# Linear attention: q projected with channels on the partitions, k and v in one product, statistics and norms of the next sequence moved

### Which function is being tuned?

```python
def attention(x, Wq, Wk, Wv, Wf, Wg1, Wg2, ln_w, Wo):     # x is layer-normed
    q = silu(x @ Wq.T).reshape(b, n, H, HD)
    k = silu(x @ Wk.T).reshape(b, n, H, HD)
    v = silu(x @ Wv.T).reshape(b, n, H, HD)
    f = log_sigmoid(x @ Wf.T)                             # one decay per head
    k = k / maximum(norm(k, axis=-1, keepdims=True), EPS_NORM)
    # step by step:  S = exp(f) * S + k v^T ;  o = q S
    o = simple_gla(q, k, v, f).reshape(b, n, d)
    o = o * sigmoid(x @ Wg1.T @ Wg2.T)
    xc = o - mean(o, axis=-1, keepdims=True)
    o = xc / sqrt(mean(xc * xc, axis=-1, keepdims=True) + EPS_LN) * ln_w
    return o @ Wo.T
x = x + attention(layernorm(x), ...)
```

### Which lines change?

q is projected with the weights as the stationary operand, so that it comes out with channels on the partitions: four products of 128 channels x 512 positions for a sequence, two ahead of chunk 0 and two ahead of chunk 6 of `project`. `qT` then holds the whole sequence, and q is neither turned nor copied. k and v come from one product 512 wide, the gate has a bank for itself. The squares of k are summed in three steps and not in two. The statistics of the next sequence's rows are taken over chunks 0 to 5 of `project` instead of at chunk 6, its first four norms are put between the score products of chunk 0 instead of ahead of them, and the first transposes later in chunk 0. At the start of the layer, norms and transposes of the first sequence come before the wait for the weights, and the semaphores are started by four engines in turn instead of by SyncE alone.

```diff
@@ -76,8 +76,10 @@
 
     def start(self):
 
-        for s in self.ordinary:
-            self.nc.sync.sem_inc(s, 1)
+        nc = self.nc
+        engines = (nc.sync, nc.scalar, nc.vector, nc.tensor)
+        for n, s in enumerate(self.ordinary):
+            engines[n % len(engines)].sem_inc(s, 1)
         if self.ordinary:
             self.nc.all_engine_barrier()
 
...
@@ -1341,7 +1343,7 @@
         gz, ftv = small_rows[0:48, :], small_rows[64:80, :]
         th = [m.sb(f"th{j}", [P, HALF]) for j in range(2)]
         tv = m.sb("tv", [P, 2, D])
-        qh = m.sb("qh", [P, C * H, HD])
+        qT = m.sb("qT", [P, 2, S])
...
@@ -1355,7 +1357,6 @@
         RF = 3
         Fr = [m.sb(f"Fr{j}", [P, H, P]) for j in range(RF)]
         held = [len(range(j, C, RF)) for j in range(RF)]
-        qT = [m.sb(f"qT{j}", [P, 2, P]) for j in range(3)]
...
@@ -1369,6 +1370,7 @@
         xmean, xrs = g.mean[:, 0:C], g.rstd[:, 0:C]
         xdm, xve, xy = (g.mean[:, C * k:C * (k + 1)] for k in (1, 2, 3))
         oT = tv[:, :, :].rearrange("p a b -> p (a b)")
+        tq = oT
...
         for c in range(C):
-            project0 += [f"qk{c}", f"vg{c}"]
-            project1 += [f"qk{c}", f"vg{c}"]
+            qs = {0: ["q0", "q1"], 6: ["q2", "q3"]}.get(c, [])
+            project0 += qs + [f"kv{c}", f"gt{c}"]
+            project1 += qs + [f"kv{c}", f"gt{c}"]
             if 1 <= c < 1 + len(output):
                 project1 += output[c - 1]
         wide = range(8)
-        early = {0: ["x0"], 1: ["x1"], 2: ["x2"], 3: ["x3"], 4: ["g1"], 5: ["zf"], 6: ["FT0"]}
-        late = {2: ["g0"], 6: ["FT1"]}
+        early = {1: ["x1"], 2: ["x2"], 3: ["x3"], 4: ["g1"], 5: ["zf"], 6: ["FT0"]}
+        late = {0: ["x0"], 2: ["g0"], 6: ["FT1"]}
...
@@ -1545,34 +1548,41 @@
 
                 def turn(b, key, c):
 
-                    pe.wait_ge(e_q.sem, e_q.after(b, c))
                     pe.wait_ge(e_k.sem, e_k.after(b, c))
                     pe.wait_ge(*banks.emptied(key, f"T{c}"))
                     bank = banks.of(key, f"T{c}")
-                    for n, t in enumerate((qh, kh)):
-                        for q in range(2):
-                            src = t[:, c * H + 8 * q:c * H + 8 * (q + 1), :].rearrange("p a b -> p (a b)")
-                            last = nc.tensor.transpose(bank[:, (2 * n + q) * P:(2 * n + q + 1) * P], src, g.ident[:, :])
+                    for q in range(2):
+                        src = kh[:, c * H + 8 * q:c * H + 8 * (q + 1), :].rearrange("p a b -> p (a b)")
+                        last = nc.tensor.transpose(bank[:, q * P:(q + 1) * P], src, g.ident[:, :])
                     last.then_inc(banks.full_sem(key, f"T{c}"), 1)
 
                 def project(b, key, more):
+
+                    def q_turned(n):
+                        pe.wait_ge(e_xT.sem, e_xT.after(b, 3))
+                        pe.wait_ge(*banks.emptied(key, f"q{n}"))
+                        bank = banks.of(key, f"q{n}")
+                        for k in range(DC):
+                            last = nc.tensor.matmul(bank[:, :], Wqkv[:, k, n % 2 * P:(n % 2 + 1) * P], xnT[:, k, n // 2 * HALF:(n // 2 + 1) * HALF],
+                                                    start=(k == 0), stop=(k == DC - 1))
+                        last.then_inc(banks.full_sem(key, f"q{n}"), 1)
 
                     for c in range(C):
                         pe.wait_ge(e_xT.sem, e_xT.after(b, c // 2))
-                        pe.wait_ge(*banks.emptied(key, f"qk{c}"))
-                        bank = banks.of(key, f"qk{c}")
+                        if c in (0, 6):
+                            q_turned(c // 3)
+                            q_turned(c // 3 + 1)
+                        pe.wait_ge(*banks.emptied(key, f"kv{c}"))
+                        bank = banks.of(key, f"kv{c}")
                         for k in range(DC):
-                            last = nc.tensor.matmul(bank[:, :], xnT[:, k, c * P:(c + 1) * P], Wqkv[:, k, 0:2 * D],
+                            last = nc.tensor.matmul(bank[:, :], xnT[:, k, c * P:(c + 1) * P], Wqkv[:, k, D:3 * D],
                                                     start=(k == 0), stop=(k == DC - 1))
-                        last.then_inc(banks.full_sem(key, f"qk{c}"), 1)
-                        pe.wait_ge(*banks.emptied(key, f"vg{c}"))
-                        bank = banks.of(key, f"vg{c}")
-                        for k in range(DC):
-                            nc.tensor.matmul(bank[:, 0:D], xnT[:, k, c * P:(c + 1) * P], Wqkv[:, k, 2 * D:3 * D],
-                                             start=(k == 0), stop=(k == DC - 1))
+                        last.then_inc(banks.full_sem(key, f"kv{c}"), 1)
+                        pe.wait_ge(*banks.emptied(key, f"gt{c}"))
+                        bank = banks.of(key, f"gt{c}")
                         pe.wait_ge(e_g1.sem, e_g1.after(b, c // 4))
-                        last = nc.tensor.matmul(bank[:, D:2 * D], gz[0:HD, c * P:(c + 1) * P], Wg2T[:, :], start=True, stop=True)
-                        last.then_inc(banks.full_sem(key, f"vg{c}"), 1)
+                        last = nc.tensor.matmul(bank[:, 0:D], gz[0:HD, c * P:(c + 1) * P], Wg2T[:, :], start=True, stop=True)
+                        last.then_inc(banks.full_sem(key, f"gt{c}"), 1)
                         if key is not None:
...
@@ -1613,7 +1623,7 @@
                         bank = banks.of(key, f"i{c}")
                         pe.wait_ge(e_st.sem, e_st.after(b, c))
                         for q in range(2):
-                            last = nc.tensor.matmul(bank[:, q * P:(q + 1) * P], qT[c % 3][:, q, :],
+                            last = nc.tensor.matmul(bank[:, q * P:(q + 1) * P], qT[:, q, c * P:(c + 1) * P],
                                                     St[c % 2][:, 8 * q:8 * (q + 1), :].rearrange("p a b -> p (a b)"), start=True, stop=True)
                         last.then_inc(banks.full_sem(key, f"i{c}"), 1)
...
@@ -1629,19 +1639,20 @@
                     for c in range(C):
                         if c + 1 < C:
                             turn(b, key, c + 1)
-                        pe.wait_ge(e_qT.sem, e_qT.after(b, c))
+                        if c == 0:
+                            pe.wait_ge(e_q.sem, e_q.after(b, 3))
                         pe.wait_ge(e_kT.sem, e_kT.after(b, c))
                         for r in range(HG):
                             pe.wait_ge(*banks.emptied(key, f"S{c}{r}"))
                         for u in range(G):
                             for r in range(HG):
                                 bank, rows = banks.of(key, f"S{c}{r}"), slice(HP * r, HP * (r + 1))
-                                last = nc.tensor.matmul(bank[:, u * P:(u + 1) * P], kT[c % 3][rows, u % 2, u // 2, :], qT[c % 3][rows, u // 2, :],
...
@@ -1664,7 +1675,9 @@
                                                         v2[:, c * D + q * P:c * D + (q + 1) * P], start=True, stop=True)
                             last.then_inc(banks.full_sem(key, f"U{c}"), 1)
                         if key is not Banks.LAST:
-                            if c == 2:
+                            if c == 0:
+                                turn_x(b + 1, key, 0)
...
 
                 def first():
 
-                    pe.wait_ge(s_w, 16 * len(loads) + 1)
-                    pe.wait_ge(s_pre, 2)
                     for jp in range(4):
                         turn_x(0, None, jp)
+                    pe.wait_ge(s_w, 16 * len(loads) + 1)
                     for h in range(2):
                         narrow(0, None, h)
                     turn_z(0, None)
                     for h in range(2):
                         sum_f(0, None, h)
+                    pe.wait_ge(s_pre, 2)
 
                 def last():
 
...
@@ -1771,13 +1784,11 @@
                     bank = banks.of(key, f"T{c}")
                     if c >= 3:
                         a.wait_ge(*banks.filled(key, f"i{c - 3}"))
-                    a.activation(qT[c % 3][:, :, :], bank[:, 0:2 * P].rearrange("p (g t) -> p g t", g=2), ACT.Copy).then_inc(e_qT.sem, 1)
                     for e in range(2):
-                        ins = a.activation(kT[c % 3][:, e, :, :], bank[:, 2 * P:4 * P].rearrange("p (g t) -> p g t", g=2), ACT.Identity,
+                        ins = a.activation(kT[c % 3][:, e, :, :], bank[:, 0:2 * P].rearrange("p (g t) -> p g t", g=2), ACT.Identity,
                                            scale=pair[:, e:e + 1])
                     ins.then_inc(e_kT.sem, 1)
                     a.wait_ge(e_kT.sem, e_kT.after(b, c))
-                    a.wait_ge(e_qT.sem, e_qT.after(b, c))
                     a.sem_inc(banks.free_sem(key, f"T{c}"), 1)
 
...
@@ -1785,20 +1796,27 @@
                     a.wait_ge(e_og.sem, e_og.before(b))
                     if key is not None:
                         root_of_o(b - 1)
+                    def gate_q(n):
+                        a.wait_ge(*banks.filled(key, f"q{n}"))
+                        if n:
```

(144 more changed lines are left out.)

3 lines of the change are left out of this document (1 added, 2 removed).

### Where does the old version spend its time?

One profiled execution on the slowest core, in us unless ns is written; L12 is line 12 of the kernel. 1 busy time (PEld: TensorE's weight loads), 2 busy tenths in 40 slices (PEclk: granted clock), 3 DMA queues, 4 the chain that ended last, 5 costly groups with the idle time before them and its releaser, 6 DMA issues. The chain is left out here.

```text
span 3381.6 us, 48410 instructions
## 1 busy us (share of the span) xinstructions
PE 2812.2 (83%) x16340; PEld 2035.0 (60%) x16340; DVE 1764.0 (52%) x2690; ACT 1729.3 (51%) x3845; POOL 1596.2 (47%) x1408
## 2 busy tenths in 40 slices
PE   4888888888875499999957887888788629999998
PEld 2444444444443388888845555555555418888887
DVE  7999999999995111111016666666666621111110
ACT  4888888888865311111116567655766651111111
POOL 4889988988864311111105455544564360111111
PEclk8999999999996699999978898888888759999999
DMA  4663222222215611123012344234422371321110
GB/s 145 176 178 104 70 69 76 70 69 75 70 63 202 215 72 71 71 72 125 16 52 104 110 128 152 82 96 126 152 82 85 129 248 74 111 88 71 71 71 16
DMA packets 162067, 343.07 MB, mean 101 GB/s; under 512 B 16711, under 2 KB 110346, under 8 KB 153632
## 3 DMA queue, kind: packets, MB, share of 16 engines
q1 hardware_dynamic: 142656, 289.09, 26.0%
q0 software_dynamic: 17920, 50.50, 4.3%
q10 hardware_dynamic: 1248, 0.31, 0.0%
HBM read 228.92 MB, written 115.12 MB: 102 GB/s over the span
## 5 line engine op out<-in xcount | busy, mean ns | idle before, releaser
L611 POOL TENSOR_TENSOR ssm_hh<-ssm_hh,ssm_crep 128x1024 f32<-128x1024 f32 x256 | 605.0, 2366 | 124.1 <-DVE ssm_hh L772 119.3
L772 DVE TENSOR_TENSOR_SCAN ssm_hh<-ssm_Ad,ssm_slot 128x1024 f32<-128x1024 f32 x256 | 584.1, 2282 | 20.6 <-DVE ssm_slot L766 0.5
L349 PE MATMUL ssm_yps<-ssm_hh,ssm_diag 128*128 128x512 f32 x1024 | 503.4, 596 | 12.6 <-POOL ssm_hh L611 12.4
L485 ACT ACTIVATE ssm_vT<-ssm_xn,ssm_BT 128x256 f32<-128x256 f32 x960 | 407.7, 496 | 0.0
L339 PEld LDWEIGHTS ssm_slot<-g_ident,ssm_vT 128*128 128x128 f32 x2048 | 231.2, 142 | 291.9 <-DVE ssm_hh L772 145.5
L339 PE MATMUL ssm_slot<-g_ident,ssm_vT 128*128 128x128 f32 x2048 | 298.5, 280 | 90.7 <-DVE ssm_hh L772 59.5
L475 ACT ACTIVATE ssm_Ad<-ssm_delta,ssm_negA 128x1024 f32<-128x1024 f32 x256 | 293.8, 1148 | 136.7 <-DVE ssm_hh L772 128.5
L1894 POOL TENSOR_TENSOR gla_Fr<-gla_Fr,gla_later 128x512 f32<-128x512 f32 x256 | 320.1, 1282 | 86.4 <-DMA gla_Fr<-gla_frow 86.2
L1158 ACT ACTIVATE f1e_h<-f1e_psH 128x512 f32<-128x512 f32 x160 | 95.5, 597 | 492.2 <-PE f1e_psH L1126 492.2
L1158 ACT ACTIVATE f2e_h<-f2e_psH 128x512 f32<-128x512 f32 x160 | 95.5, 597 | 491.9 <-PE f2e_psH L1126 491.9
L766 DVE SCALAR_TENSOR_TENSOR ssm_slot<-ssm_Ad,ssm_slot 128x1024 f32<-128x1024 f32 x256 | 309.5, 1209 | 25.9 <-PE ssm_slot L339 21.5
(11 more groups left out here) (324 smaller groups left out, 4454.1 us busy)
## 6 DMA issues: line engine op xcount, KB each, us to landing
ssm_crep<-ssm_crows SPq DMA_DIRECT2D x128, 512.0 KB, 3.7
gla_Fr<-gla_frow SPq DMA_DIRECT2D x64, 1024.0 KB, 4.6
slots<-g_zero SPq DMA_DIRECT2D x54, 771.0 KB, 10.3
f1e_rows<-slots SPq DMA_DIRECT2D x40, 514.0 KB, 10.1
f2e_rows<-slots SPq DMA_DIRECT2D x40, 514.0 KB, 10.2
f1w<-in_W SPq DMA_DIRECT2D x16, 1024.0 KB, 7.9
f2w<-in_W SPq DMA_DIRECT2D x16, 1024.0 KB, 7.8
g_xres<-in_x SPq DMA_DIRECT2D x8, 1024.0 KB, 11.7
```

The lines of the kernel that those rows point to most:

```text
L349: last = nc.tensor.matmul(yps[:, c, h * HALF:(h + 1) * HALF], diag[:, k, :], hh[t % RING][:, h * HALF:(h + 1) * HALF], start=(n == 0), sto ...
L485: ins = a.activation(vT[N % 2][:, q, :], xn[b % 2][:, q, :], ACT.Copy, scale=BT[b % 2][:, q % 2, q // 2, n:n + 1])
L611: p_.tensor_tensor(hh[t % RING][:, :], hh[t % RING][:, :], crep[N % 3][:, :], ALU.mult).then_inc(s_hc, 1)
L772: v.tensor_tensor_scan(hh[t % RING][:, :], Ad[t % 3][:, :], slot[t % 2][:, :], 0.0, ALU.mult, ALU.add).then_inc(s_h, 1)
```

### What were the times without the change?

| what | before |
|---|---|
| median time of three runs | 3383.15 us |
| the profiled execution's own time | 3383.41 us |
| its span | 3381.6 us |
| TensorE matmul (PE) busy | 2812.2 us, 83% |
| TensorE weight load (PEld) busy | 2035.0 us, 60% |
| VectorE (DVE) busy | 1764.0 us, 52% |
| ScalarE (ACT) busy | 1729.3 us, 51% |
| GpSimd (POOL) busy | 1596.2 us, 47% |
| TensorE clock granted, mean of the execution | 0.927 of 2.4 GHz |

### Did it help?

Run time went down by 0.95%.

The changed kernel took 3351.91 us, the median of four runs (3350.89 to 3354.04), beside 3383.93 us for the kernel before: a ratio of 0.9905, 95% interval 0.9893 to 0.9917, so 32 us less. The time predicted was 3342 us, within a range of 3322 to 3368.

The account below looks back on a forecast made before the run. ScalarE was taken to bound the chunks, VectorE the projection's end, TensorE the projection itself. 5.3 us for each of 8 sequences (42 us), plus 3 us once, less a few on GpSimd, gave 3342 us, range 3322 to 3368.

Parts of the forecast that it names:

- The start: Start of the layer: the earlier start and the semaphores started by four engines give an estimated 3 us once.
- the state that GpSimd carries: State chain on GpSimd: a few us of the gain will be lost to it.
- The projections: Per sequence: 2.3 us at the projection's end, and 0.4 us in the projection itself, where TensorE sets the pace.
- ScalarE sets the pace: Attention chunks: exponentials wait only 11.1 us against 306.1 us of work; q copies of 384 ns each stand between them.
- the next engine: Chunks: GpSimd is near, masking for four times 1282 ns in most chunks, so no more gain per chunk was expected.
- the chunks would give 2.6 us per sequence: Chunks: removing the seven of eight q copies that lie inside them gives about 2.6 us per sequence.
- the end of a projection: Path on VectorE: statistics spread, last sum of squares half as long, a q copy gone; 2.3 us per sequence.
- the rest of it: Projection itself: equal wide products give 0.8 us less ScalarE and VectorE losses at its start; 0.4 us taken.
- The strongest way to the other side: TensorE granted 1.2 GHz for a third of each projection: 8 us more per sequence, about 3405 us; slower had 0.06.

### Why was the prediction right, and where it was off?

The time was in the range and 10 us above the point: 42 us of gain were forecast and 32 measured. The direction and the causes of the gain were right, but that the sum came so close is in part luck. The chunks of all sequences gained 4.2 us in the change as made, where 21 were forecast (2.6 for each of eight). The start gained more than forecast, and some 4 us that were taken off for the state that GpSimd carries were not seen as a loss of its own. The projections gave what was forecast.

**The main cause of the gain is the new form of q, k and v itself.** With only the new products and without the turns and copies of q the kernel took 3356.6 us beside 3384.9, which is 28.3 us less: 17.0 in the chunks and 8.4 in the projections by its trace. The other parts of the change added to this and, as told below, took most of the chunks' part back. The argument was that ScalarE sets the pace in the chunks, since its exponentials waited 11.1 us against 306.1 us of work, so that each 384 ns copy taken away shortens a chunk. This is what happened wherever nothing else interfered: a distance between the exponentials of two neighbouring chunks fell from 7.57 to 7.28 us, from 7.61 to 7.32, from 7.66 to 7.37, about 0.3 us and not 0.38. The copy was priced by its duration, but the next instruction on ScalarE starts before it ends. In the kernel before, chunk 1 of the fourth sequence:

```profile
2163.35 0.38 ACT L1774 ACTIVATE gla_qT<-gla_bank 128x256 f32<-128x256 f32 x1 [0.18 <-ACT gla_tv L1831]
2163.63 0.83 ACT L1776 ACTIVATE gla_kT<-gla_bank,gla_pair 128x256 f32<-128x256 f32 x2
```

From start to start it is 0.28 us, and 0.26 to 0.28 for all 64 copies. One distance, from chunk 3 to chunk 4, fell by more, mostly from about 10.8 to 9.8 us. There ScalarE waits for TensorE's products inside a chunk, before and after:

```profile
2180.87 0.60 ACT L1831 ACTIVATE gla_tv<-gla_bank 128x512 f32<-128x512 f32 x1 [2.65 <-PE gla_bank L1606]
```

```profile
2161.78 0.60 ACT L1849 ACTIVATE gla_tv<-gla_bank 128x512 f32<-128x512 f32 x1 [1.91 <-PE gla_bank L1616]
```

So here the argument that ScalarE sets the pace doesn't hold, and the gain is TensorE's: over this stretch of the fourth sequence the granted clock was 0.74 before and 0.88 after, and TensorE has two transposes of q fewer in each chunk. These weren't tested apart. GpSimd, the next engine, with masks of four times 1.28 us, did not take the 0.3 us back.

**The step that failed is that the chunks would give 2.6 us per sequence in the change as made.** They gave 0.5. The copies did pay: with the placement of the norms and transposes as it was, the seven distances of a sequence sum to 53.8 us, against 56.1 before, 2.2 us less. That is near 2.6, though by the two parts just told and not by seven copies of 0.38 us. But the change also moved the next sequence's first transposes late in chunk 0 and their copy behind the exponentials of chunk 1. The prediction had no term for this, although the move was in the diff. It made a new wait: the next transposes use the same PSUM bank, waited for that copy, and stood on TensorE ahead of the products inside chunk 0, for which ScalarE then waited 3.2 us. The distance from chunk 1 to chunk 2 rose from 7.49 to 11.01 us, while the one before it fell from 6.77 to 5.70. Undoing the move alone took the changed kernel from 3351.9 to 3334.2 us, and putting only the second transposes behind the products took it to 3338.4 us. In the kernel before, the same move alone cost 8 us (3392.9 beside 3385.2). So the change kept 32 us of about 50 that its other parts are worth.

**The projections were right in their sum.** The prediction gave 2.3 us to the end of a projection, where the statistics of the next sequence stood, and 0.4 us to the rest of it. From the start of a projection to the first exponentials the eight sequences take 21.3 us less in all, 2.7 us each. The statistics are much of this: taken in one piece again, they cost 12.5 us, 1.8 us for each of seven sequences. They stood between the seventh and the last k on VectorE, and the sum of squares, the exponents and everything behind need the last k. The products, the tanh and the missing q copy without the rest gave 8.4 us in all of the same stretch. The split into 2.3 and 0.4 us itself was not measured.

**The start was too small in the sum.** 3 us once were forecast; with the start alone changed, the kernel took 3379.7 us beside 3384.9, 5.2 us less (95% interval of the ratio 0.9975 to 0.9995, which is 2 to 8 us). The traces show it: before, TensorE's first transposes came 16.3 us after the load of x was issued, and they waited for weights that they don't use. After the change it is 11.3 us. The load itself is issued 16.0 us after the last product of the layer before and not 17.9, with the semaphores started by four engines. The first memset comes 6.9 us earlier.

**The strongest way to the other side did not occur.** A lower clock of TensorE in a third of each projection would have cost 63 us by the prediction's sum. The clock granted over the attention was 0.90 after the change and 0.88 before, and a chunk's four 512-wide products took 1.88 us. The clock shows in the new stall. There the granted clock was 0.50 (1.2 GHz) from 2138.7 to 2145.9 us, and TensorE had idled for 2.8 us up to 2135.8, so the transposes and products on the chain took 1.11 and 1.93 us; in the kernel before with only the placement changed, they took 0.66 and 1.08 us at the same place in the work, at a granted clock of 1.00.

The parts don't add up exactly: 28.3 for q, k and v, 5.2 for the start, 12.5 for the statistics and -17.7 for the placement make 28.3 us, and 32.0 were measured. With the statistics and the placement taken against the kernel before that was timed beside them, they are 11.2 and -19.0 us, and the parts make 25.7. The last sum of squares over two chunks instead of four was not run alone, and the medians carry 2 us or so of doubt each; what the remaining 4 to 6 us are stays open.

### What carries over to other kernels?

When one engine sets the pace, look not only at what is taken off it but at every instruction that a change moves past another. A transfer through a shared bank ties the order of two engines, and work placed ahead of a critical product on an in-order engine makes the product wait for whatever that work waits for. Price each moved item by the later of its producers and by who stands behind it in the same queue. Work that fills no gap at the end of a phase should leave the path between the last input and the first output, as the statistics did here.

### What did the runs show of the hardware?

**A loop's branch has a price on VectorE, and queued work hides it.** In the sequences inside the loop the first score product on VectorE starts 3.35 us after the first exponentials, in the sequence that is written out behind the loop 1.36 us. The two in the kernel after, first inside and then outside the loop:

```profile
2133.99 0.69 DVE L2184 TENSOR_TENSOR gla_Ag<-gla_bank,gla_Dg 128x512 f32<-128x512 f32 x1 [3.20 <-ACT gla_Dg L1861]
```

```profile
2460.04 0.69 DVE L2184 TENSOR_TENSOR gla_Ag<-gla_bank,gla_Dg 128x512 f32<-128x512 f32 x1 [1.04 <-ACT gla_Dg L1861]
```

The exponentials that the first one is said to wait for were done at about 2131.8. The trace also holds the sequencer's own records, which the views leave out: behind the compare-and-branch of the loop nothing is issued on VectorE for 2.76 to 2.83 us, in all five passes of the loop that follow another, and for 0.11 us where the loop is left. The Trainium skill, in "Advanced Engine Details and Errata", Control Flow Timing, gives about 108 ns for a compare-and-branch; the 0.11 us at the loop's exit agrees, the taken branch on VectorE doesn't. Before, four norms (3.86 us) had been queued ahead of the branch, and VectorE worked through them meanwhile. Moving them behind it exposed the gap. It did not set the time here: outside the loop, without the gap, chunk 1 to chunk 2 was still 10.86 us. With the second transposes put behind the products the same distance was 7.83 us outside the loop and 8.92 inside, so there the gap is likely part of the 1.1 us. ScalarE's taken branch cost 0.10 us in the same passes, and GpSimd's 0.26 to 0.31 us, from the branch to the next record. Why VectorE's costs more isn't shown.

**The same norm takes two to almost four times as long while GpSimd works.** One 128x256 subtraction and product on VectorE from SBUF to SBUF, between the score products of chunk 0, took 0.40 us with GpSimd idle and 0.75 to 1.47 us beside GpSimd's masks, while the score products, which read one operand from PSUM, took 0.67 to 0.69 us in both cases. Two rows of the kernel after, the first beside a mask, the second with GpSimd idle:

```profile
2134.60 1.17 DVE L2037 TENSOR_SCALAR gla_xn<-g_xres,g_mean,g_rstd 128x256 f32 x1
...
2137.57 0.40 DVE L2037 TENSOR_SCALAR gla_xn<-g_xres,g_mean,g_rstd 128x256 f32 x1
```

The Trainium skill says in "SBUF — State Buffer", Who interferes with whom, that VectorE and GpSimd share one pair of SBUF ports, and that an instruction of the one which needs it waits until the other's is done. By that rule, the trace agrees: the slow norms end 0.15 us after the mask that they started beside (in the fourth sequence masks end at 2135.62 and 2136.89 us, the norms at 2135.77 and 2137.04). The slow norms stood between the score products of chunk 0 and are part of why its last score product started 7.25 us after the first exponentials.
